# Memory layer of a five-layer model: the order of a step on TensorE and VectorE

## The edit

Eight pieces of work move within `step(u)`, five on TensorE and three on VectorE; the computation and its instructions stay the same, and the other engines' lists too.

- TensorE: projection 2 of unit u + 1 goes between the two Gram groups; the query recall of chunk 0 goes behind the last key turning and the key inner products; projection 7 goes ahead of the key recall of chunk 1; the scores of the second half of the heads go behind the two output turnings of chunk 1.
- VectorE: the row maxima of the first half of the heads go ahead of the first half of chunk 1's chain; the taking of projection 0 goes from the beginning of a step to the end of the one before, its cosine product and shuffle ahead of the weighing of the output and its last part behind it.
- The wait that guards the buffer of projection 0 now names the first group of scores of the unit before, no longer both.

```diff
@@ -1488,8 +1488,8 @@
         def step(u):
             m = chunk(u, 0)
             gram(u, 0, (masked, cnt(u, 2, 2)))
+            project(u + 1, 2)
             gram(u, 1, (gram_kept, cnt(u, 2, 1)))
-            project(u + 1, 2)
             values(u + 1, 0)
             if m:
                 recall_keys(u, 0)
@@ -1497,9 +1497,9 @@
             keys_turned(u, 0, 1)
             project(u + 1, 3)
             keys_turned(u, 1, 0)
-            recall_queries(u, 0, (gram_kept, cnt(u, 2, 2)))
             keys_turned(u, 1, 1)
             inner_keys(u, 0)
+            recall_queries(u, 0, (gram_kept, cnt(u, 2, 2)))
             project(u + 1, 4)
             inner_queries(u, 0)
             project(u + 1, 5)
@@ -1509,8 +1509,8 @@
             project(u + 1, 6)
             scores(u + 1, 0, (o_kept, cnt(u, 2, 1)))
             out_turned(u, 0, 1)
+            project(u + 1, 7)
             recall_keys(u, 1)
-            project(u + 1, 7)
             values(u + 1, 2)
             inner_keys(u, 1)
             if u + 2 < UNITS:
@@ -1523,9 +1523,9 @@
             densities(u + 1)
             if m + 1 < LAST:
                 update_state(u, 1)
-            scores(u + 1, 1, (o_kept, cnt(u, 2, 2)))
             out_turned(u, 1, 0)
             out_turned(u, 1, 1)
+            scores(u + 1, 1, (o_kept, cnt(u, 2, 2)))
             out_projected(u)
 
         def closing_step(u):
@@ -1750,17 +1750,20 @@
         dve.wait_ge(consts, ONE + 4)
         every = lambda q: q.unsqueeze(1).to_broadcast([P, US, 4])
 
-        def take_projection(u, n):
+        def take_projection(u, n, parts=(0, 1)):
             pair = s.bank(PR + n % 2).rearrange("p (c t) -> p c t", c=2)
             p = n // 2
             cos = s.rope_cos[:, QT * (u % 4):QT * (u % 4) + QT].unsqueeze(1).to_broadcast([P, 4, QT])
             both = lambda a: a.rearrange("p c (s t) -> p (c s) t", s=2)
-            dve.wait_ge(relued, cnt(u, 8, n + 1))
-            if n == 0:
-                dve.wait_ge(scored, cnt(u, 2, 0))
-            dve.wait_ge(roped, max(ONE, cnt(u, 8, n - 1)))
-            dve.tensor_tensor(both(ktmp[:, p % 2, :, :] if n % 2 else tq[:, p, :, :]), both(pair), cos, ALU.mult).then_inc(cos_ready, 1)
-            dve.stream_shuffle(rot[:, n % 2, :, :].rearrange("p c t -> p (c t)"), s.bank(PR + n % 2), SWAP).then_inc(rot_ready, 1)
+            if 0 in parts:
+                dve.wait_ge(relued, cnt(u, 8, n + 1))
+                if n == 0 and u:
+                    dve.wait_ge(scored, cnt(u, 2, -1))
+                dve.wait_ge(roped, max(ONE, cnt(u, 8, n - 1)))
+                dve.tensor_tensor(both(ktmp[:, p % 2, :, :] if n % 2 else tq[:, p, :, :]), both(pair), cos, ALU.mult).then_inc(cos_ready, 1)
+                dve.stream_shuffle(rot[:, n % 2, :, :].rearrange("p c t -> p (c t)"), s.bank(PR + n % 2), SWAP).then_inc(rot_ready, 1)
+            if 1 not in parts:
+                return
             if n == 0 and u > 1:
                 dve.wait_ge(q_ready, cnt(u - 1, 2, 0))
             dve.wait_ge(exped, cnt(u, 8, n + 1))
@@ -1887,9 +1890,10 @@
             row_maxima(0, 1)
 
         def step(u):
-            take_projection(u + 1, 0)
             if u:
                 add_out(u - 1)
+            else:
+                take_projection(1, 0)
             row_weights(u, 0)
             take_projection(u + 1, 1)
             sum_keys(u + 1, 0)
@@ -1906,14 +1910,18 @@
             take_projection(u + 1, 5)
             states_added(u, 0)
             sum_keys(u + 1, 2)
+            row_maxima(u + 1, 0)
             chain(u, 1, 0)
-            row_maxima(u + 1, 0)
             take_projection(u + 1, 6)
             chain(u, 1, 1)
             take_projection(u + 1, 7)
             sum_keys(u + 1, 3)
             place_z(u + 1)
+            if u + 2 < UNITS:
+                take_projection(u + 2, 0, (0,))
             out_weighed(u, 1)
+            if u + 2 < UNITS:
+                take_projection(u + 2, 0, (1,))
             density_math(u + 1)
             if chunk(u, 1) < LAST:
                 states_added(u, 1)
```

## What the kernel has to compute

```python
def step(carry, inp):
    mem, z = carry
    q_s, k_s, v_s, qn_s, kn_s = inp
    scores = jnp.einsum('bhnd,bhmd->bhnm', q_s, k_s) * SCALE
    scores = jnp.where(mask, scores, -jnp.inf)
    sdpa = jnp.einsum('bhnm,bhmd->bhnd', jax.nn.softmax(scores, axis=-1), v_s)
    sq = elu1(qn_s)
    num = jnp.einsum('bhnk,bhkv->bhnv', sq, mem)
    den = jnp.einsum('bhnk,bhk->bhn', sq, z)[..., None]
    mem_out = num / (den + 1e-06)
    out = beta * mem_out + (1.0 - beta) * sdpa
    sk = elu1(kn_s)
    prev_v = jnp.einsum('bhnk,bhkv->bhnv', sk, mem) / jnp.einsum('bhnk,bhk->bhn', sk, z)[..., None]
    mem = mem + jnp.einsum('bhnk,bhnv->bhkv', sk, v_s - prev_v)
    z = z + sk.sum(axis=2)
    return ((mem, z), out)
```

## The kernel as it stood

| what | value |
|---|---|
| time, median of 3 runs | 2067.71 us (2058.89 to 2068.0) |
| profiled execution: its time, its span | 2064.46 us, 2062.6 us |
| TensorE (PE) busy, share of the span | 1723.6 us, 84% |
| VectorE (DVE) busy | 1489.2 us, 72% |
| ScalarE (ACT) busy | 1014.0 us, 49% |
| GpSimd (POOL) busy | 873.4 us, 42% |
| memory layer, 762 to 1440 us: PE, DVE busy | 597.52 us, 562.13 us of 678.00 us |
| granted TensorE clock in that stretch | 0.98 of full speed |

### Profiler output for the unedited kernel

One profiled execution on the slowest core, in us unless ns is written; L12 is line 12 of the kernel. 1 busy time (PEld: TensorE's weight loads), 2 busy tenths in 40 slices (PEclk: granted clock), 3 DMA queues, 4 the chain that ended last, 5 costly groups with the idle time before them and its releaser, 6 DMA issues. The chain is left out here.

```text
span 2062.6 us, 63139 instructions
## 1 busy us (share of the span) xinstructions
PE 1723.6 (84%) x26252; PEld 1018.7 (49%) x26252; DVE 1489.2 (72%) x2794; ACT 1014.0 (49%) x1745; POOL 873.4 (42%) x875
## 2 busy tenths in 40 slices
PE   6999999997389579998888889888874796899976
PEld 2222222223278346766666677666653683333432
DVE  4888888882756388888888888888837462677874
ACT  3677877875112355545444544444431112656653
POOL 1444444430634175656555655555505441112110
PEclk7899999998689779999999999999996896999998
DMA  6930000002122100000000000000021221000000
GB/s 242 417 135 1 2 1 1 2 1 93 40 61 64 46 7 19 19 19 10 20 19 16 15 21 20 9 18 19 19 87 47 58 69 50 0 0 6 11 10 16
DMA packets 55429, 88.19 MB, mean 43 GB/s; under 512 B 10112, under 2 KB 42240, under 8 KB 54784
## 3 DMA queue, kind: packets, MB, share of 16 engines
q1 hardware_dynamic: 50048, 73.90, 10.2%
q0 software_dynamic: 5120, 10.53, 1.6%
HBM read 27.47 MB, written 46.43 MB: 36 GB/s over the span
## 5 line engine op out<-in xcount | busy, mean ns | idle before, releaser
L1095 DVE TENSOR_REDUCE work<-psum 128x1 f32<-128x512 f32 x512 | 325.7, 686 | 68.8 <-PE psum L933 55.7
L1026 ACT ACTIVATE work<-psum 128x512 f32<-128x512 f32 x512 | 277.7, 596 | 91.8 <-PE psum L944 79.2
L933 PE MATMUL psum<-work 32*128 32x512 bf16 x1024 | 197.4, 394 | 13.3 <-POOL work L875 6.0
L944 PE MATMUL psum<-work 32*128 32x512 bf16 x1024 | 200.3, 384 | 9.8 <-ACT work L1026 9.8
L1678 POOL TENSOR_TENSOR work<-work,w 128x512 f32<-128x512 f32 x128 | 139.5, 1090 | 112.0 <-DVE work L1763 106.8
L1329 PE MATMUL psum<-xn,w 128*128 128x256 f32 x512 | 148.0, 414 | 43.9 <-DVE work L1767 34.3
L1566 ACT ACTIVATE work<-psum 128x512 f32<-128x512 f32 x128 | 76.5, 598 | 213.1 <-PE psum L1329 212.3
L1688 POOL TENSOR_TENSOR work<-work 64x512 f32<-64x512 f32 x128 | 162.4, 1269 | 17.4 <-PE psum L1351 9.6
L2175 POOL DMA_INDIRECT moe_out<-work x96 | 98.3, 1024 | 117.8 <-DVE work L2390 98.0
L956 PE MATMUL psum<-work 128*32 128x512 f32 x1024 | 138.1, 612 | 4.9 <-ACT work L1026 4.9
L933 PEld LDWEIGHTS psum<-work 32*128 32x128 bf16 x1024 | 44.9, 92 | 192.7 <-DVE work L1095 116.0
(11 more groups left out here) (332 smaller groups left out, 3884.0 us busy)
## 6 DMA issues: line engine op xcount, KB each, us to landing
moe_in<-sq SPq DMA_DIRECT2D x64, 512.0 KB, 6.2
sq<-work SPq DMA_DIRECT2D x320, 32.0 KB
work<-expert_w SPq DMA_DIRECT2D x2, 4624.0 KB, 14.5
work<-moe_in SPq DMA_DIRECT2D x52, 129.0 KB, 2.2
rs<-moe_out SPq DMA_DIRECT2D x16, 256.0 KB, 4.3
w<-weights SPq DMA_DIRECT2D x1, 3440.0 KB, 13.2
x<-x_in SPq DMA_DIRECT2D x4, 512.0 KB, 5.4
out<-x SPq DMA_DIRECT2D x8, 256.0 KB, 2.0
```

The lines of the kernel that those rows point to most:

```text
L933: mm = pe.matmul(bank_of("max", n), qop[rows(r), Q % QBUF, part, qt * P:(qt + 1) * P], kop[rows(r), Q // KV % 2, part, :], start=part == 0 ...
L944: mm = pe.matmul(bank_of("exp", n), kop[rows(r), Q // KV % 2, part, kt * P:(kt + 1) * P], qop[rows(r), Q % QBUF, part, :], start=part == 0 ...
L1026: act.activation(E[:, kt % 2, r, :], bank_of("exp", n), ACT.Exp).then_inc(exped, 1)
L1095: dve.tensor_reduce(mx[:, Q % 2, qt, r:r + 1], bank_of("max", n), AX.X, ALU.max).then_inc(maxed, 1)
```

## Expected

TensorE was taken to set the memory layer's pace, each idle time closed counting 15 times. The output projection's 9.6 us plus a few microseconds from VectorE made about 12 us off 2067.7: 2056 us, range 2037 to 2071.

## Measured

The kernel now needs 0.85% less time.

The changed kernel takes 2045.05 us (median of 5 runs, 2039.6 to 2047.76); five runs of the kernel before, on record with them, have a median of 2067.25 us (2058.28 to 2068.0). The recorded ratio is 0.9915, with a 95% interval of 0.9887 to 0.9943. That is 0.85% or about 17.5 us of 2060, and this is what the text explains. The two profiled spans, 2062.6 and 2037.7 us, differ by more, 24.9 us: 7.8 us of this lie ahead of the memory layer, whose first projection starts at 708.0 us against 715.8. The profiled execution of the changed kernel was also the fastest of its five, with a mean granted clock of 0.934 where the others have 0.927 to 0.930, so its trace shows the change at its best.

The account below looks back on a forecast made before the run.

Parts of the forecast that it names:

- the main term: Before the output projection at a step's end: TensorE's 0.74 us wait for ScalarE's copy goes, 9.6 us over 13 occurrences.
- The Gram groups: Second Gram group's 0.69 us wait for ScalarE goes (9.6 us over 14), cancelled by 0.6 us at the last key turning.
- Row maxima and projection 7: Chunk 1's key recall starts 1.1 us later, VectorE's chain loses 1.4 us; projection (u+2, 0) starts when it did.
- The early taking of projection 0: VectorE's early cosine product and shuffle fill waiting time; the gain dies against the output projection, for which it waits anyway.
- the 30.6 us in which projections wait for VectorE: TensorE's idle time ahead of projections, waiting for VectorE in the memory layer: 30.6 us, predicted to stay.
- The few microseconds for VectorE running earlier: In the memory layer, VectorE running earlier adds a few microseconds, bringing the predicted sum to about 12 us.
- The feared way to the other side: Later recall delays inner products and state 1.1 us a step, key turning's new wait stays: near 2080 us; slower 0.11.

## Afterwards

### Why the prediction was right, and where a term was mis-sized

The prediction was 2056 us, faster, with a range of 2037 to 2071; 2045.05 us were measured. The direction and the main term were right; a second term was left out. Places in a step are given below in us after its first Gram group, as means of seven steps of one trace; the middle steps are the 13 of a trace without the first, the last and the closing one.

**The main cause, the output projection's wait.** The prediction said that the wait of 0.74 us for ScalarE's copy of the turned output would go, as the score matmuls now cover the copy, and put 9.6 us on it, the sum of 13 waits; 15 steps make 11 us. It went: in the trace after the output projection starts straight behind the scores, with no idle time in 14 of 15 steps, where the trace before has 0.74 us in all 15. This is the main cause. With this move alone the kernel took 2050.82 us against 2059.32 (ratio 0.9953), and the whole change with only this move undone took 2060.51 us (ratio 1.0007), as long as the kernel before. In steps at full clock, the three kernels without this move (the one before and two others) are 0.73 to 0.85 us a step longer than the changed one, about the size of the wait; times 15 that is 11 to 13 us.

**The Gram groups.** The prediction said that half a projection between the two Gram groups takes away 0.69 us of wait, and that the new wait at the last key turning, estimated at 0.6 us, cancels it. The wait there measured 0.57 us in a step of the trace after, the queries' inner products start 13.41 us into the step against 13.33 before, and the change without these two moves took 2041.4 us (ratio 0.9922 [0.9896, 0.9947], the whole change 0.9915). Right in mechanism and size.

**Row maxima and projection 7: the mis-sized step.** The prediction said that projection 7 makes the key recall of chunk 1 1.1 us later, that the row maxima shorten VectorE's chain behind it, and that the two balance, so that the projection behind that chain (projection 0 of unit u + 2) starts when it did. It starts 0.64 us earlier, 29.99 us into the step against 30.63, because the recall became only 0.62 us later and not 1.1: it had waited for the state anyway, on average 0.31 us, and projection 7 fills that. As time on TensorE's path this is worth little, for a reason that the prediction did not have. The second state update needs 16 copies that SyncE issues one after the other behind VectorE's product of the later recall. The first copy is issued 28.19 us into the step against 27.52, and the last issue ends at 40.54 against 39.20. So the densities are 1.28 us earlier, but the update comes to a wait for those copies (0.93 us in one step, 11.2 us in all) and starts 42.13 us into the step against 42.26. In 9 of the 12 updates of the trace after it starts 1.41 to 1.43 us behind the last issue, in 1 of 12 before. These moves alone gave 2057.37 us against 2059.32, a ratio of 0.9990 whose interval includes 1.

**The clock: the term left out.** The prediction read the 1.76 us wait of that projection as idle time only. In the kernel before, the granted clock behind it is 0.50 in 6 of 13 middle steps, and the recall that takes 1.93 us at full clock takes 2.97 us there. The moves split the wait into 0.93 us and 0.64 us, and the trace after has no such step among the 13. One trace is little, but those of the eight kernels that were run agree: with the wait in one piece, as in the kernel before, the clock fell behind it in 15 of 39 middle steps, with the wait split in 1 of 65. The 6 steps with the lower clock are 1.56 us longer before than after, the others 0.85 us: 0.7 us times 6, some 4 us in these two traces. Over the timed runs the mean clock rises from 0.9256 to 0.9296, or to 0.9285 without the profiled execution; within one kernel's runs 0.001 more clock goes with 1.6 us less (one slope fitted to all kernels' runs), so I estimate 5 to 6 us of the 17.5 for the clock and the rest for the wait. This share is an estimate; no run changed the clock alone. With only the row maxima and projection 7 put back, the clock is at 0.9263 and the time at 2049.86 us, but the interval of that ratio, 0.9918 to 0.9978, overlaps that of the whole change. The Trainium skill, page "TensorE: Matmul & The Clock Gate", section "A second HAM failure mode: psum-queue depth-cycling", says of another kernel that short idle times between groups of matmuls came often enough to make the clock swing between half and full rate. The trace agrees that short idle times can do it: 0.50 behind 1.76 us of idle time. It does not agree that their number decides: two shorter ones in the same place left the clock at 1.00 in the trace after.

**The early taking of projection 0.** The prediction said that VectorE's gain from it dies against the output projection. In steps at full clock that holds: without it they are 0.11 us longer, which is within the scatter. But the kernel without it took 2049.29 us at a lower mean clock (0.9279), 4.2 us above the changed kernel's median and 7.9 us above that of the change without the two Gram moves, which ran on the same chip. Its four middle steps with the lower clock carry the difference between the traces. Why the early taking steadies the clock is not settled: TensorE's waits for VectorE are the same in both, and all five falls in those steps follow waits of 1.70 to 2.20 us that go with the loading of instructions, which the changed kernel has as well (up to 2.19 us), without a fall.

**The rest of the sum.** The prediction left the 30.6 us in which projections wait for VectorE as they were. In sum they stayed: 16.7 us are left there, and 17.0 us are new at the key inner products, also for VectorE. The few microseconds for VectorE running earlier (2.4 of the predicted 12) stand in no run as such. The feared way to the other side did not come: with the recall 0.62 us later the second state update is not later, 42.13 us against 42.26. Its price of 2080 us also does not follow from its terms: 1.1 us times 15 on top of the predicted 2056 is 2072; 2080 needs the 0.6 us of the key turning as well, which the Gram groups give back.

The term of 9.6 us for the main wait came close to the 11 us of it, so the forecast of this move was not luck; that the total lay in the range, with the clock left out, owes something to the width of the range. Two things made the result lower than 2056: the clock, and the base. The first three runs of the kernel before had a median of 2067.71 us; on the chips of the experiments it took 2059.3, so that the predicted 12 us were 0.57% and the measured change 0.85%.

### What to carry to other kernels

Where an engine with a full queue waits for another engine's copy of its own result, put work that needs nothing of it between the two; this is worth the wait, once per pass, if nothing later takes it back. Follow each saved microsecond to the next wait that does not depend on this engine and count what remains there: two pairs of moves were taken back by such waits, one by copies of turned keys and one by copies issued behind VectorE's chain. A single long wait of TensorE can cost more than its length; ask what the granted clock is behind it, and whether it can be split. Here the split alone gained nothing that could be measured (2057.37 us against 2059.32); what it adds to the other moves lies within the intervals (ratio 0.9948 without it, 0.9915 with it). And before a difference between two traces is explained, ask where their executions lie among the timed runs: here the changed kernel's was the fastest of five.

### What the runs showed of the hardware

One wait of 1.76 us in a step of about 50 us was often, not always, followed by a stretch at half clock: in 6 of 13 steps of the kernel before, with the same wait in the others too, and in 15 of 39 steps over the three kernels that have it. Split into one of 0.93 to 1.29 us and one of at most 0.64 us it was followed by one in 1 of 65 steps. A group of 64 recall matmuls took 2.97 us there and 1.93 to 1.95 us at full clock.

TensorE's idle times for which the views show no releaser go with the loading of instructions: all 85 over 1 us in the middle steps of the eight traces end 1.2 to 1.6 us after the end of a 16 KB packet of the queue `q8 instruction`. The longest is 2.20 us, and a trace has 7 to 14 of them.

The 16 copies of a second state update keep SyncE's queue 11 to 12 us from the first issue to the last, in one step before and in one after:

```profile
1027.59 12.06 SPq L1310 DMA_DIRECT2D sq<-work  x16
```

```profile
1015.01 11.23 SPq L1310 DMA_DIRECT2D sq<-work  x16
```

That is 0.7 to 0.75 us each (12.06 and 11.23 us over 16), and the update that needs them starts 1.42 us after the last (1027.66 less 1026.24). SyncE takes the 16 without a gap: VectorE's second product, which the 9th copy needs, is done at 1018.1 us, and the 9th starts at 1019.99 us straight behind the 8th. So this series, from VectorE's first product on, sets how early the update can run, and not VectorE's last product.
